# A graph attention layer on 8 cores: own features in contiguous pieces on two queues, own dots from PSUM, statistics of group 1 inside the first steps

## The diff under test

The own features become a tensor of four contiguous pieces (two tiles each). SyncE's queue issues the first two, then adjacency pair 0, group 1, adjacency pair 1 and W; ScalarE's queue issues the score matrix and the other two pieces. The dots of the own scores read wa from PSUM and only the second wa is copied to SBUF. ScalarE makes mask 0 ahead of r's exponential, and measures tiles 0, 1 and 2 of group 1 inside steps 0 and 1 and no longer ahead of r's exponential. The counts of the matmuls on ones go from 12, 14, 8 to 20, 12, 6.

```diff
@@ -69,7 +69,7 @@
 ACT_OUTS = 4
 NORM_STEPS = 2
 PACK_STEPS = 3
-WARM_FIRST, WARM_SECOND, WARM_THIRD = 12, 14, 8
+WARM_FIRST, WARM_SECOND, WARM_THIRD = 20, 12, 6
 CHUNK = 1024
 CHUNKS = N // CHUNK
 FOURS = TILES // 4
...
@@ -77,7 +77,8 @@
 
 def build_program(nc):
 
-    x_dram = nc.dram_tensor("x_nodes", [GROUPS, PART, GROUP, F], FP32, kind="ExternalInput").ap()
+    x_own_dram = nc.dram_tensor("x_own_pairs", [GROUP // 2, PART, 2, F], FP32, kind="ExternalInput").ap()
+    x_dram = nc.dram_tensor("x_nodes", [GROUPS - 1, PART, GROUP, F], FP32, kind="ExternalInput").ap()
     adj_dram = nc.dram_tensor("adj_columns", [PAIRS, PART, PAIR, ROWS], I32, kind="ExternalInput").ap()
     adj_row_dram = nc.dram_tensor("adj_rows", [OWN, PART, N], I32, kind="ExternalInput").ap()
     w_dram = nc.dram_tensor("w_rows", [PART, KC, O], FP32, kind="ExternalInput").ap()
...
@@ -319,7 +320,7 @@
 
         VALUES_IN = ((0, 1), (2,), (3,), (4,), (5,), (6,), (7,), ())
         HIGHS_IN = ((0, 1, 2), (3,), (4,), (5,), (6,), (7,), (), ())
-        ACT_MEASURED_IN = (((), (3,), (4,), (), (), (), (), ()),) \
+        ACT_MEASURED_IN = (((0, 1), (2, 3), (4,), (), (), (), (), ()),) \
             + (((0,), (1,), (2,), (3,), (), (), (), ()),) * (GROUPS - 1)
         MEASURED_IN = (((), (), (5,), (6, 7), (), (), (), ()),) \
             + (((4,), (5,), (6,), (7,), (), (), (), ()),) * (GROUPS - 1)
...
@@ -336,7 +337,7 @@
 
                 if n - X_RING >= 1:
                     sync.wait_ge(centred_ready, (n - X_RING + 1) * GROUP)
-                sync.dma_start(x_ring[:, (n - 1) % X_RING, :, :], x_dram[n]).then_inc(x_loaded[(n - 1) % X_RING], 16)
+                sync.dma_start(x_ring[:, (n - 1) % X_RING, :, :], x_dram[n - 1]).then_inc(x_loaded[(n - 1) % X_RING], 16)
 
             def load_adj(m):
 
...
@@ -344,14 +345,14 @@
                     sync.wait_ge(mask_ready, (m - ADJ_RING + 1) * PAIR)
                 sync.dma_start(adj_ring[:, m % ADJ_RING, :, :], adj_dram[m]).then_inc(adj_loaded[m % ADJ_RING], 16)
 
-            for i in range(GROUP // 2):
-                sync.dma_start(x_own[:, 2 * i:2 * i + 2, :], x_dram[0][:, 2 * i:2 * i + 2, :]).then_inc(x_first[i], 16)
-            sync.dma_start(score_sb[:, :], score_dram).then_inc(attn_loaded, 16)
+            for i in range(2):
+                sync.dma_start(x_own[:, 2 * i:2 * i + 2, :], x_own_dram[i]).then_inc(x_first[i], 16)
+            load_adj(0)
             load_x(1)
-            load_adj(0)
+            load_adj(1)
             sync.dma_start(w_sb[:, :, :], w_dram).then_inc(w_loaded, 16)
             per_group = GROUP // PAIR
-            for m in range(1, PAIRS):
+            for m in range(2, PAIRS):
                 if m == PAIRS // 2:
                     hinted = sync.mark_branch_hint_location()
                 load_adj(m)
...
@@ -461,9 +464,9 @@
                 nc.scalar.activation(values[:, n % VALUE_RING, k, HIGH, 0:F], centred[:, n % 2, k, :], ACT.Copy,
                                      scale=value_scale[:, j:j + 1]).then_inc(high_ready, 1)
 
-            def keep_wa(a):
-                act.wait_ge(wa_done, a + 1)
-                nc.scalar.activation(wa_bc[:, a, :], ps_wa[a], ACT.Copy).then_inc(wa_ready, 1)
+            def keep_wa():
+                act.wait_ge(wa_done, 2)
+                nc.scalar.activation(wa_bc[:, :], ps_wa[1], ACT.Copy).then_inc(wa_ready, 1)
 
             def keep_r(half):
                 rows = slice(half * ROWS // 2, (half + 1) * ROWS // 2)
...
@@ -471,25 +474,21 @@
                 nc.scalar.activation(r_bc[:, rows], ps_r[half][:, :], ACT.Copy).then_inc(r_ready, 1)
 
 
+            act.dma_start(score_sb[:, :], score_dram).then_inc(attn_loaded, 16)
+            for i in range(2, GROUP // 2):
+                act.dma_start(x_own[:, 2 * i:2 * i + 2, :], x_own_dram[i]).then_inc(x_first[i], 16)
             for k in range(BY_ACT[0]):
                 mean_by_act(0, k)
             for k in range(BY_ACT[0]):
                 squares_by_act(0, k)
             for k in range(GROUP):
                 centre(0, k)
-                if k == 5:
-                    keep_wa(0)
-            keep_wa(1)
-            measured_before = BY_ACT[1] - sum(len(tiles) for tiles in ACT_MEASURED_IN[0])
-            for k in range(measured_before):
-                mean_by_act(1, k)
-            for k in range(measured_before):
-                squares_by_act(1, k)
+            keep_wa()
+            make_mask(0)
             act.wait_ge(const_ready, 6)
             act.wait_ge(s1_ready, 1)
             nc.scalar.activation(r_own[:, :], s1_own[:, :], ACT.Exp, bias=ln_weight[:, 0:1], scale=SLOPE - 1.0) \
                 .then_inc(r_exp_ready, 1)
-            make_mask(0)
             exps(0)
             keep_r(0)
             value_high(0, 0)
...
@@ -616,12 +615,12 @@
                                                  ALU.add)
                 op.then_inc(chain_step, 1)
 
-            def dot(n, k, a, raw, dotted, place):
+            def dot(n, k, wa, raw, dotted, place):
 
                 j = n * GROUP + k
                 dve.wait_ge(centred_ready, j + 1)
                 nc.vector.scalar_tensor_tensor(out=dot_out[:, place, :], in0=centred[:, n % 2, k, :], scalar=1.0,
-                                               in1=wa_bc[:, a, :], op0=ALU.mult, op1=ALU.mult,
+                                               in1=wa, op0=ALU.mult, op1=ALU.mult,
                                                accum_out=raw[:, j:j + 1]).then_inc(dotted, 1)
 
             def dot_s2(n, k):
...
@@ -629,7 +628,7 @@
                     dve.wait_ge(s1_dotted, k + 1)
                 else:
                     dve.wait_ge(s2_dotted, (n - 1) * GROUP + k + 1)
-                dot(n, k, 1, raw_s2, s2_dotted, k)
+                dot(n, k, wa_bc[:, :], raw_s2, s2_dotted, k)
 
             def finish_s2(p):
                 dve.wait_ge(s2_dotted, PARTS[p][1])
...
@@ -687,8 +686,8 @@
 
             def dot_s1(k):
                 if k == 0:
-                    dve.wait_ge(wa_ready, 1)
-                dot(0, k, 0, raw_s1, s1_dotted, k)
+                    dve.wait_ge(wa_done, 1)
+                dot(0, k, ps_wa[0], raw_s1, s1_dotted, k)
 
             for i in range(FIRST_STEPS):
                 first = BY_ACT[0] + 2 * i
...
@@ -704,7 +703,7 @@
             dve.wait_ge(s1_dotted, GROUP)
             dve.wait_ge(rstd_ready, 1)
             nc.vector.tensor_tensor(s1_own[:, :], raw_s1[:, :], rstd[:, 0:OWN], ALU.mult).then_inc(s1_ready, 1)
-            dve.wait_ge(wa_ready, 2)
+            dve.wait_ge(wa_ready, 1)
             dot_s2(0, 0)
             dot_s2(0, 1)
             dve.wait_ge(r_exp_ready, 1)
```

More of the change, by code:

```diff
@@ L105, in build_program @@
         attn_col = score_sb[:, KC * F:].rearrange("p (c a) -> p c a", c=KC)
-        wa_bc = sb("wa_bc", [PART, 2, F], FP32)
+        wa_bc = sb("wa_bc", [PART, F], FP32)
         x_own = sb("x_own", [PART, GROUP, F], FP32)
@@ L368, in general @@
             def general():
-                for n in range(GROUPS):
-                    sync.dma_start(g_feat[:, group_of(n), :], x_dram[n]).then_inc(g_x_loaded, 16)
+                for i in range(GROUP // 2):
+                    sync.dma_start(g_feat[:, 2 * i:2 * i + 2, :], x_own_dram[i]).then_inc(g_x_loaded, 16)
+                for n in range(1, GROUPS):
+                    sync.dma_start(g_feat[:, group_of(n), :], x_dram[n - 1]).then_inc(g_x_loaded, 16)
                 sync.wait_ge(g_s2T_ready, 1)
@@ L556, in general @@
             def general():
-                act.wait_ge(g_x_loaded, 16 * GROUPS)
+                act.wait_ge(g_x_loaded, 16 * (GROUPS - 1 + GROUP // 2))
                 act.wait_ge(g_shift_ready, 1)
@@ L1059 @@
         in_maps.append({
-            "x_nodes": np.ascontiguousarray(x[nodes].reshape(GROUPS, GROUP, PART, F).transpose(0, 2, 1, 3)),
+            "x_own_pairs": np.ascontiguousarray(x[own].reshape(GROUP // 2, 2, PART, F).transpose(0, 2, 1, 3)),
+            "x_nodes": np.ascontiguousarray(x[nodes[ROWS:]].reshape(GROUPS - 1, GROUP, PART, F).transpose(0, 2, 1, 3)),
             "adj_columns": np.ascontiguousarray(adj_own.T.reshape(PAIRS, PAIR, PART, ROWS).transpose(0, 2, 1, 3)),
```

## The computation

```
h = relu(layernorm(x))                   # x: 8192 x 256, float32
h = h @ W                                # W: 256 x 256
s1, s2 = h @ attn[:256], h @ attn[256:]
e = leaky_relu(s1[:, None] + s2[None, :], 0.2)
e = where(adj > 0, e, -9e15)             # adj: 8192 x 8192, int32
out = x + elu(softmax(e, axis=1) @ h)
```

## Baseline

| | us |
|---|---|
| time, median of 3 runs | 207.15 (207.01 to 207.26) |
| the profiled execution's own time | 207.01 |
| its span, slowest core (all cores 203.9 to 205.2) | 205.2 |
| TensorE busy | 195.8 (95%) |
| VectorE busy | 162.7 (79%) |
| ScalarE busy | 157.4 (77%) |
| GpSimd busy | 15.2 (7%) |
| share of the chain that ended last: TensorE, DMA, ScalarE | 78%, 9%, 6% |

### Profiler output for the unedited kernel

One profiled execution on the slowest core, in us unless ns is written; L12 is line 12 of the kernel. 1 busy time (PEld: TensorE's weight loads), 2 busy tenths in 40 slices (PEclk: granted clock), 3 DMA queues, 4 the chain that ended last, 5 costly groups with the idle time before them and its releaser, 6 DMA issues.

```text
span 205.2 us, 4578 instructions; the slowest of 8 cores (203.9 to 205.2 us)
## 1 busy us (share of the span) xinstructions
PE 195.8 (95%) x1670; PEld 172.0 (84%) x1670; DVE 162.7 (79%) x474; ACT 157.4 (77%) x364; POOL 15.2 (7%) x18
## 2 busy tenths in 40 slices
PE   8299999999999999999999999999999999999992
PEld 8289888888888888888888888888888888888871
DVE  0377999999999999999999999978986663034453
ACT  2589999999999999999999999999788000034441
POOL 1030003002100300120030002001200000000000
PEclk9959999999999999999999999999999999999998
DMA  4999999999999989989997999855400000001111
GB/s 46 339 308 347 319 337 345 308 340 340 335 310 300 276 299 268 324 281 273 276 315 262 289 311 319 262 216 193 182 0 3 0 2 3 0 0 54 51 51 51
DMA packets 7653, 43.80 MB, mean 213 GB/s; under 512 B 848, under 2 KB 1872, under 8 KB 2640
## 3 DMA queue, kind: packets, MB, share of 16 engines
q1 hardware_dynamic: 7632, 43.52, 65.8%
HBM read 42.47 MB, written 1.05 MB: 212 GB/s over the span
## 4 chain that ended last, share of the span: by engine, by line
PE 78%; DMA 9%; ACT 6%; SPq 2%; DVE 2%; issue 1%; DVEq 0%
PE acc L936 25%; PE acc L933 25%; PE acc L934 24%; DMA arena<-adj_columns 9%; PE acc L970 4%; ACT arena L412 3%; ACT arena L444 1%; PE acc L961 1%; SPq L348 1%; ACT arena L461 1%; SPq L345 1%; DVE arena L683 1%; ACT act_out L424 0%; SPq L352 0%; ACT act_out L430 0%
## 5 line engine op out<-in xcount | busy, mean ns | idle before, releaser
L936 PE MATMUL acc<-arena 128*128 128x257 f16 x512 | 139.5, 275 | 0.0
L934 PE MATMUL acc<-arena 128*128 128x257 f16 x512 | 139.0, 272 | 0.0
L933 PE MATMUL acc<-arena 128*128 128x257 f16 x512 | 138.7, 272 | 0.1
L683 DVE SCALAR_TENSOR_TENSOR arena<-r_bc,u_word,arena 128x1024 f32<-128x1024 f32 (+1 forms) x65 | 82.2, 1264 | 8.6 <-PE acc L936 7.9
L412 ACT ACTIVATE arena<-arena 128x1024 bf16<-128x1024 int32 x64 | 66.6, 1042 | 0.3 <-DMA arena<-adj_columns 0.3
L934 PEld LDWEIGHTS acc<-arena 128*128 128x128 f16 x512 | 49.6, 97 | 8.2
L933 PEld LDWEIGHTS acc<-arena 128*128 128x128 f16 x512 | 50.4, 99 | 6.7 <-DVE arena L683 0.4
L936 PEld LDWEIGHTS acc<-arena 128*128 128x128 f16 x512 | 49.7, 97 | 6.4
L461 ACT ACTIVATE arena<-arena,value_scale 128x256 f16<-128x256 f32 x64 | 30.2, 494 | 0.1
L671 DVE SCALAR_TENSOR_TENSOR arena<-arena,value_scale 128x256 f16<-128x256 f32 x64 | 29.7, 475 | 0.0
L623 DVE SCALAR_TENSOR_TENSOR dot_out<-arena,wa_bc 128x256 bf16<-128x256 f32 x72 | 27.1, 417 | 1.8 <-ACT wa_bc L466 1.2
(11 more groups left out here) (61 smaller groups left out, 87.6 us busy)
## 6 DMA issues: line engine op xcount, KB each, us to landing
arena<-adj_columns SPq DMA_DIRECT2D x32, 1024.0 KB, 7.6
arena<-x_nodes SPq DMA_DIRECT2D x7, 1024.0 KB, 11.0
x_own<-x_nodes SPq DMA_DIRECT2D x4, 256.0 KB, 7.2
out_rows<-out_rows_sb SPq DMA_DIRECT2D x8, 128.0 KB, 1.7
score_sb<-w_columns_attn SPq DMA_DIRECT2D x1, 258.0 KB, 7.6
w_sb<-w_rows SPq DMA_DIRECT2D x1, 256.0 KB, 13.5
```

The costliest lines, as they stand in the source:

```text
L683: nc.vector.scalar_tensor_tensor(out=word[:, j % WORD_RING, rows], in0=r_bc[:, rows], scalar=u_word[:, j:j + 1], in1=mask[:, j % MASK_RING ...
L933: nc.tensor.matmul(sums, high, value_high, start=(j == 0), stop=False)
L934: last = nc.tensor.matmul(sums, rest, value_high, start=False, stop=False)
L936: last = nc.tensor.matmul(sums, high, value_rest, start=False, stop=(j == TILES - 1))
```

## Forecast, written ahead of the run

The prediction took the last word of group 0, at the end of ScalarE's chain, to bound the kernel; -0.5, +0.89 and some -0.35 us left about zero, so 207.2 us, between 206.0 and 208.0.

## Measured

Run time went up by 1.8%.

| | before | after |
|---|---|---|
| time, median, us | 207.09 (4 runs) | 210.78 (4 runs, 210.56 to 211.41) |
| the profiled execution's own time, us | 207.01 | 211.41 |
| its span, slowest core, us | 205.2 (core 2) | 209.5 (core 7) |
| spans of all cores, us | 203.9 to 205.2 | 207.6 to 209.5 |
| TensorE / VectorE / ScalarE busy, us | 195.8 / 162.7 / 157.4 | 195.8 / 162.6 / 157.1 |

The change makes the kernel slower by 3.7 us: the ratio is 1.0175, with an interval of 1.0148 to 1.0201. The engines are busy for as long as before; the work only ends later.

A forecast was written before the change was run, and what follows sets the result against it.

The forecast's parts named there:

- the end follows from the last word of group 0: End of the kernel: set by when group 0's words reach TensorE, the last finished at 39.67 us before the change.
- I expect s1 0.9 us earlier and r's exponential at about 14.95, 2.1 us earlier: Start of the kernel: gains expected from the earlier score matrix and reading PSUM directly; aggregation begins about 2 us earlier.
- the rest of the sum: Last word of group 0: -0.5 us from the mask, +0.89 for the tile behind, some 0.35 off, about zero left.
- mask 4 bound by its pair: ScalarE in the steps: would reach this mask at 24.0 us, but its adjacency pair holds it until 24.1.
- 0.35 us in case the loads gain more: Last word of group 0: allowance subtracted from +0.4 us for faster loads, leaving about zero.
- The tile of statistics behind mask 4: ScalarE in the steps: one of three returned tiles falls behind the mask and adds 0.89 us to the last word.
- TensorE starts early and then waits ahead of step 7: TensorE's aggregation: begins about 2 us earlier, but the gain is not kept; it already waited some 0.4 us there.
- The strongest way to slower: Adjacency pair lands no earlier than 24.58 us and the tile behind costs its full 0.89 us: 208.0 us.
- The fast case: Start of the loads: both queues fill the slow first 6 us, everything moves up by 1 us, time near 206.2 us.

## Looking back

### Why the time went up and not sideways

**The main cause.** Half of the own features arrive too late. They were put on ScalarE's queue while SyncE's queue carried 1 MB loads of adjacency tiles and of group 1. The last own tiles are measured at 12.2 to 14.1 us and not at 8.5 to 10.0. The change was to win time ahead of r's exponential and to pay for it with three tiles of statistics (2.7 us) moved into the steps; the late pieces took the gain and left the cost. On five of the eight cores the exponential is only 0.2 to 0.6 us later than before on the same core, but the last word of group 0, which the end follows, is 3.1 to 3.6 us later.

With all four pieces issued first on one queue, and all else of the change kept, the kernel took 207.55 us, 0.6 above the kernel before on the same chip in place of 3.7. With the pieces left on ScalarE's queue but the big loads held back until they had landed, the last tiles were measured at 8.0 to 9.8 us, so the queue by itself is not slow: the competition with the big loads is what delays them. That kernel took 211.54 us, since the adjacency tiles then came too late (the mask of step 4, called mask 4 here, which in the kernel before stood waiting for its pair, came at 27.84 us on one of its slow cores in place of 24.58).

The DMA view of the changed kernel on its slowest core shows the competition, from 6 to 9 us and from 9 to 12 us; q1 is SyncE's queue and q10 ScalarE's, with packets, MB and share of 16 engines.

```profile
...
q1 hardware_dynamic: 129, 0.59, 74.9%
q10 hardware_dynamic: 168, 0.31, 31.4%
...
```

```profile
...
q1 hardware_dynamic: 102, 0.74, 73.2%
q10 hardware_dynamic: 91, 0.16, 19.8%
...
```

From 9 to 12 us the two queues move nearly as many packets, 102 and 91, but 0.74 and 0.16 MB: the packets of the big loads have 7.3 KB on average and those of the own pieces 1.8. So the own pieces get a fifth of the bytes. Ahead of that, from 6 to 9 us, they get a third. The Trainium skill, "DMA: Bandwidth & Descriptors", section "Queues, rings and completion order", says that each DMA engine goes round the queues it has work for and takes a packet of one before it turns to the next. The trace agrees, as far as the profile's counts of packets tell: 102 to 91. The same page, section "Issuing engines are not separate DMA queues", says that transfers of several issuing engines share the same DMA engines and interleave, and here they do: both queues together moved 300 GB/s in that stretch, and one queue alone moved 333 in the same stretch of the kernel with all four pieces on it.

**Point by point.**

- The prediction held that the end follows from the last word of group 0. That is right: the word moved from 39.67 to 43.96 us and the span from 205.2 to 209.5. Up to it the 4.3 us are made of three parts. r's exponential moved from 17.05 to 18.73 us (1.7). From there to mask 4 it is 9.3 us and not 7.5: two tiles of statistics (1.8) were added. Mask 0 was taken out of that stretch, but ScalarE then waits 1.5 us for the first scores s2 where it waited 0.3, so this wins nothing. From mask 4 to the word it is 0.9 more, for the third tile.
- **The step that failed** was "I expect s1 0.9 us earlier and r's exponential at about 14.95, 2.1 us earlier", s1 being the own scores from which r is made. It took the own pieces to land as before, and the loads to gain a little from the second queue. s1 came 2.8 us later on the slowest core, and the exponential 1.7 us later (0.2 to 2.3 later, core by core). ScalarE was not at mask 4 at 24.1 us but at 27.99, with its pair long there.
- With the pieces on one queue the rest of the sum could be seen at work: mask 4 bound by its pair at 24.20 us (24.1 predicted), the tile behind it paid in full, 207.55 us against the 207.2 predicted. Even there two terms were mis-sized: s1 came 2.2 us earlier (13.70 against 15.86 us) and not 0.9, and the exponential at 13.79 us. That this hardly moved the time is the pair's doing: ScalarE reaches mask 4 early and waits 1.2 us for it.
- The prediction took off 0.35 us in case the loads gain more. No run shows that: with one queue the pair landed 0.4 us earlier than before, which the 24.1 already held, and the last word came 0.5 us later than before, where the sum had about zero.
- The tile of statistics behind mask 4 was put at 0.89 us, and that held: from mask 4 to the end of the last word it is 27.99 to 43.96 us against 24.58 to 39.67. The kernel before with the three tiles moved into the steps, and nothing else, took 208.76 us against 206.97, so the three tiles in the steps alone cost 1.8 us there.
- "TensorE starts early and then waits ahead of step 7": it did not start early. It began the aggregation at 24.37 us, 3.5 us late; ahead of step 7 it still waits, for 0.3 us. Late s1 leaves it idle for 8.0 us (5.8 to 8.0 on all cores), since the 12 matmuls on ones of the second batch are done near 12 us. The granted clock falls to 0.50, which is the 1.2 GHz level: the spread of r takes 1.94 us and not 1.06, and six matmuls on ones 2.77 us ahead of the first real one. The Trainium skill, "TensorE: Matmul & The Clock Gate", section "What's actually happening", has an idle array's clock pass half of the pulses; the trace agrees, with 0.50 after the idle stretch.
- This second chain, from TensorE's start to the end, is hardly shorter than the first, which is why taking the statistics out of the steps again changed little: 210.40 us. The last word came earlier, but TensorE's late start (24.09 us, and 184.2 from there to the end) then set the end. With TensorE kept busy by 24 more matmuls on ones in that kernel, the start moved 1.2 to 1.7 us nearer to the first half word, but the time did not fall (212.05 us), for three cores ended some 3.5 us late for a reason that stays open. So that the clock costs TensorE's start is shown; that it would give the time back is not: four cores of one execution had shorter spans (205.7 to 206.8 us against 207.4 to 208.2), the kernel as a whole took longer.
- The strongest way to slower, 208.0 us, let the tiles and the pair do their worst, and no load come later than before. The path that came true was not among those weighed: a second queue does not only add bytes, it also divides them anew between the loads. The fast case, 206.2 us if both queues fill the slow first 6 us, had its condition met on the slowest core (0.72 MB there against 0.38 before), but the last own pieces still came later.

The stretches of the changed kernel around TensorE's start, slowest core (PE, PEld, DVE, ACT, POOL busy, clock, DMA share, GB/s):

```profile
...
16.00:20.00 4.00, 0.00 (x0) 0.00 (x0) 3.97 (x27) 2.47 (x6) 1.44 (x1) 0.50 1.01 330
20.00:24.00 4.00, 3.93 (x19) 3.96 (x20) 3.70 (x17) 3.29 (x8) 0.00 (x0) 0.50 1.01 342
24.00:28.00 4.00, 4.00 (x31) 3.30 (x31) 3.89 (x9) 4.00 (x13) 0.00 (x0) 0.80 0.80 242
...
```

0.50 in both stretches up to 24 us is half speed for the spread and for most of the matmuls on ones. The first real matmuls still take 0.42 us each, and 0.27 only from 25.6 us on; the clock is back at full within the third stretch.

### What to carry to other kernels

Put a small load that everything waits for on a second queue only if the first has nothing big behind it: here both queues moved nearly as many packets, and the loads with packets four times as large took four fifths of the bytes. When work is moved out of a wait into steps that already run without a gap, it adds its full length to them, however free the old place looks in a busy share. And when data comes later than a stretch of filler matmuls was cut for, the idle hole costs twice, once as the wait and once as half the clock behind it; after such a change, look at the granted clock by stretches.

### What the runs showed of the hardware

- Reading PSUM in place of SBUF cost the own dots nothing: 0.34 us from one to the next, 0.35 before, and 0.42 us each.
- With 24 more matmuls on ones in TensorE's list, three of eight cores of one execution ended 6.2 to 6.4 us behind the end of their last VectorE operation and not 2.6 to 3.0. Up to there the timeline of core 3 runs like that of core 0. The DMA view from 203 to 212 us, first of core 0 and then of core 3, on q8, a queue of instructions:

```profile
...
q8 instruction: 1, 0.02, 1.0%
...
```

```profile
...
q8 instruction: 2, 0.03, 1.8%
...
```

From 200 us on both cores have two such packets, so core 3 loads nothing more; it loads later. On the four short cores one of the two starts at 200.7 to 202.8 us, ahead of their last VectorE operation. On the three long ones it starts at 206.3 to 207.5 us, on each 2.8 us behind the end of that operation, which is about where the other cores' spans end. A late instruction load that the end waits for would fit, but no run isolated it, nor what makes it late.
